# A graph attention and mixture-of-experts kernel: ScalarE makes z and GpSimd the combine rows of twelve blocks, TensorE reads the second expert weights in place, and the result rows lie tile-contiguous

## The chip, the core and the metric

The kernel runs on one core of a Trainium2 chip. The metric is the device time of one execution in microseconds (us). The engines are TensorE (PE, with its weight load PEld), VectorE (DVE), ScalarE (ACT), GpSimd (POOL) and SyncE (SP); each runs its own instructions in order and they meet at semaphores. A difference of about 0.2% is what a measurement of this kernel can tell from none.

## The reference, cut to what matters

```python
x = x + gnn(layernorm(x), adj)          # 3327 tokens of 128 values, adj 3327 x 3327, about 1% ones
x = x + ffn(layernorm(x))

def gnn(f, adj):
    Qn, Kn = cos_normalize(f @ Wq.T), cos_normalize(f @ Wk.T)
    att = softmax(where(adj > 0, Kn @ Qn.T, NEG), axis=1)
    prop = att @ f                       # rows without a neighbour keep f
    return 0.5 * prop + 0.5 * f

def ffn(z):                              # 64 experts, 128 -> 256 -> 128, two per token
    top, idx = top_k(z @ Wr + br, 2); gates = softmax(top)
    combine = zeros(T, 64).at[rows, idx].add(gates)
    return sum(combine[:, e:e+1] * (relu(z @ W1[e] + b1[e]) @ W2[e] + b2[e]) for e in range(64))
```

## The kernel before

The 3327 tokens are padded to 26 tiles of 128 and handled as 13 blocks of two tiles. There are four stages.

**Setup** makes the first layer norm, Q and K and their transposes.

**The attention loop** runs over the 13 blocks (`b`), and in each over 13 pairs of key tiles (`k`, `PAIRS`). For one pair PE makes a bank of 128 x 512 scores with the mask added (`scores`, L620 and L623), ACT takes the exponential twice, into float32 `p32` and float16 `phi` (`exps`, L853 and L854), DVE makes the low part `plo = p32 - phi` (`low`, L1009), and PE adds `phi` and `plo` times f to the accumulator (`accumulate`, L641 to L645). PE is three pairs ahead with its scores. DVE also turns the adjacency of the next block into a mask, in four pieces at k = 1, 5, 7 and 8 (`convert`, L948).

**Routing** of block e = b - 1 is threaded through block b by `route_step(e, k)` on each engine. At k = 0 DVE reads the softmax sums from the accumulator (`den`, `guard`), at 2 it makes the new x, at 3 its moments. POOL makes the residual of the block (L477, L483, L486), issues the four indirect DMAs that scatter the rows of the block before (`scatters`, L510; two tiles, two choices each), and then 1/std of the new x (`second_norm`, L491 and L493), writes the row destinations into the payload (L497), and copies z there (L502). At k = 6 DVE makes z = (x - mean)/std (L1063) for which it waits for L493 and L497. At 7 and 8 PE transposes z (L655) and multiplies it with the router (L661), at 9 DVE finds the two best experts, at 10 the one-hot rows (`oh`, `c_all`), at 11 the gates (L1015 to L1017) and the combine rows (`combine_rows`, L1020 and L1022), while PE makes the ranks (L668 and after), and at 12 DVE makes the positions (L1095 to L1101), which the scatters need. After block 12 its own routing runs alone, with matmuls of no use between (`stay_awake`, L562), and a table of 115 expert tiles (`table`) is made.

**The expert tiles**: 115 tiles of up to 128 rows, in a ring of 12 (`RING`; a turn is one round of it). SP loads a tile from `xs` (L387), PE transposes it (L730), multiplies with W1 (L738) and then with W2 (L751); DVE copies the weights of the tile's expert to `w1s` (L1177) and `w2s` (L1189), addressed by registers which it loads once per turn from the table; ACT and DVE do the two halves of the relu, ACT scales the result by the gate (L902), and POOL scatters it to `yt` with one indirect DMA (L543).

**The end**: SP loads `yt` in eight parts of at least 512 B rows (L398; row t*128 + p, so a partition's tiles lie far apart), DVE adds them to x (L1235), with the share of b2 between (L1224), and SP stores x (L405).

What sets the order is the code as written: each engine's block is in program order, and semaphores carry the dependences. Semaphore `pstep_s` counts POOL's steps in a block.

Of the kernel before, what the change touches and what calls it, by code (L numbers as in the profile page):

```python
# [23 lines left out]
P = 128  # L24
TILES = -(-N_TOK // P)
# [6 lines left out]
RING = 12  # L32
# [8 lines left out]
LOOP_LINKS = 30  # L41
# [7 lines left out]
def gnn_moe_program(nc, x_in, adj_in, wqk_in, wr_in, br_in, w1_in, w2_in, b2_in, out):  # L49
# [5 lines left out]
    with ExitStack() as ctx:  # L55
# [81 lines left out]
        r2 = sb("r2", [P, 2], fp32)  # L137
        zt = sb("zt", [P, 2, P], fp32)
# [27 lines left out]
        w2s = phi[:, 0:3, :].rearrange("p r n -> p (r n)").bitcast(fp32).rearrange("p (s n) -> p s n", s=3)  # L166
# [48 lines left out]
        ypad_s = sem("y_padding_made")  # L215
# [35 lines left out]
        cmb_s = sem("combine_made")  # L251
        rank_s = sem("ranks_made")
# [15 lines left out]
        w2s_s = sem("w2_picked")  # L268
# [37 lines left out]

        def wait_scattered(eng, it, c):
            if not isinstance(it, int) or it > 0:
                eng.wait_ge(ysc_s[c], it * 16)
# [21 lines left out]
        def _(sp):  # L331
# [6 lines left out]
            for s in range(2):  # L338
# [4 lines left out]
              .then_inc(padw_s, 16)  # L343

# [31 lines left out]
            sp.wait_ge(tab_s, 1)  # L376
            for c in range(2):
                sp.wait_ge(scat_s[c], 64 * (BLOCKS // 2 + (1 - c)))
            row_regs = entry_registers(sp, "row")

            def load_turn(it, n):
                for c0 in range(0, n, 4):
                    some = min(4, n - c0)
                    rows = load_entries(sp, row_regs[c0:], it * RING + (P + c0), some, XS_ROWS - P)
# [6 lines left out]
            for c in range(RING):  # L391
                sp.wait_ge(ysc_s[c], (TURNS + (c < REST)) * 16)
            sp.wait_ge(ypad_s, 1)
            for h, (t0, t1) in enumerate(CHUNKS):
                whole = min(t1, TILES - 1)
                for c in range(2):
                    src = yt[c * NPAD:(c + 1) * NPAD, :].rearrange("(t p) d -> p t d", p=P)
                    sp.dma_start(y_sb[c][:, t0:whole, :], src[:, t0:whole, :]).then_inc(y_in_s[h][c], 16)  # L398
                    if t1 == TILES:

                        sp.dma_start(y_sb[c][0:112, t1 - 1, :], src[0:112, t1 - 1, :]).then_inc(y_in_s[h][c], 16)
                        sp.dma_start(y_sb[c][112:127, t1 - 1, :], src[112:127, t1 - 1, :]).then_inc(y_in_s[h][c], 16)
# [7 lines left out]
        def _(pool):  # L410
# [37 lines left out]
            link(pool.iota(dest[:, :, :], [[NPAD, 2], [P, TILES]], base=0, channel_multiplier=1))  # L448
# [26 lines left out]
            def residual(e, hurry):  # L475
# [6 lines left out]
                pool.wait_ge(pstep_s, e * 4 + 1)  # L482
                pool.tensor_tensor(g_sb[:, 1], g_sb[:, 0], guard[:, :, None].to_broadcast([P, 2, D]), ALU.mult)\  # L483
                    .then_inc(pstep_s, 1)
                pool.wait_ge(pstep_s, e * 4 + 2)
# [791 lines left out]
```

## Time and profile before

| What | Value |
|---|---|
| Three runs: median (lowest to highest) | 545.0 us (544.25 to 545.55) |
| The profiled execution: time, span | 544.4 us, 542.5 us |
| Busy share of the span: PE, PEld, DVE, ACT, POOL | 89%, 79%, 77%, 62%, 51% |
| Mean granted TensorE clock | 0.969 of 2.4 GHz |
| Setup / attention loop / routing of block 12 / expert tiles / end | 0 to 58 / 58 to 348.5 / 348.5 to 369.5 / 369.5 to 523.5 / 523.5 to 542.5 us |

The span is the time from the first to the last instruction; 1.9 us lie outside it. In a timeline row the columns are the start in us, the duration in us, the engine, the line, the operation, output and input with partitions and elements, and the count; in brackets stands how long the engine idled before and what ended that. Matmuls are pipelined, so the durations of neighbouring matmuls overlap and the difference of starts tells the pace.

### The profile page before, as it was taken

Reading aid. Unit: us, or ns where it says so; the run is one execution under the profiler, and the core shown is the slowest. Engines: PE = TensorE matmul, PEld = TensorE weight load, DVE = VectorE, ACT = ScalarE, POOL = GpSimd, SP = SyncE. Lnnn points to the kernel's source line nnn. Section 1 sums busy time; section 2 is a strip of 40 time slices with the busy share of each in tenths; the row PEclk is TensorE's granted clock in tenths of the full one; section 3 lists DMA queues with packets and bytes.
Section 4 is the critical chain, followed back from the end, with each engine's and each line's share of the span. In section 5 each row is a group of like instructions: output and inputs, shape, how many; then the busy total and the mean of one; then the engine's idle time right before and its main releaser. Section 6 shows DMA issues by size and latency. Waiting matters only on the chain.

```text
span 542.5 us, 16908 instructions
## 1 busy us (share of the span) xinstructions
PE 481.6 (89%) x5307; PEld 428.1 (79%) x5307; DVE 416.3 (77%) x1167; ACT 338.1 (62%) x802; POOL 276.6 (51%) x345
## 2 busy tenths in 40 slices
PE   5764999999999999999999999978999999999970
PEld 4443799998898988889888899867888878888850
DVE  3897568888989888898888987864777666777626
ACT  3797666766656666666666657304777667777620
POOL 7896105335072451724517245162777777777740
PEclk8799799999999999999999999998999999999995
DMA  9990776564845548435263329413333333322139
GB/s 343 208 160 0 283 256 235 227 212 164 319 143 214 207 166 313 152 126 196 102 243 134 136 82 422 158 37 80 90 87 92 83 93 87 78 54 52 32 77 301
DMA packets 44555, 87.43 MB, mean 161 GB/s; under 512 B 6683, under 2 KB 36728, under 8 KB 39788
## 3 DMA queue, kind: packets, MB, share of 16 engines
q1 hardware_dynamic: 38668, 79.89, 45.9%
q0 software_dynamic: 5344, 6.91, 4.0%
q8 instruction: 18, 0.29, 0.2%
q10 hardware_dynamic: 512, 0.23, 0.1%
q14 instruction: 13, 0.11, 0.1%
HBM read 74.14 MB, written 16.96 MB: 168 GB/s over the span
## 4 chain that ended last, share of the span: by engine, by line
PE 40%; DVE 25%; issue 13%; POOL 10%; DMA 3%; DVEq 3%; ACT 3%; SPq 2%; POOLq 0%; ACTq 0%
PE score L623 8%; DVE plo L1009 6%; PE acc L738 4%; DVE big L948 4%; PE route L751 4%; PE score L751 4%; POOL xs L510 3%; PE acc L641 3%; PE acc L645 3%; PE score L620 3%; PE acc L643 3%; PE spare L738 3%; PE score L730 2%; POOL yt L543 2%; POOL w_sb L463 2%
## 5 line engine op out<-in xcount | busy, mean ns | idle before, releaser
L623 PE MATMUL score<-big 128*128 (+1 forms) x1014 | 159.2, 275 | 0.0
L853 ACT ACTIVATE p<-score 128x512 f32<-128x512 f32 x169 | 100.9, 597 | 77.2 <-PE score L623 60.0
L543 POOL DMA_INDIRECT yt<-big x115 | 112.6, 979 | 44.2 <-ACT big L902 26.5
L641 PE MATMUL acc<-fx,phi 128*128 128x129 f16 x676 | 124.6, 220 | 8.2 <-DVE plo L1009 8.2
L1009 DVE TENSOR_TENSOR plo<-p,phi 128x512 f16<-128x512 f32 x169 | 118.8, 709 | 13.9 <-ACT phi L854 9.7
L645 PE MATMUL acc<-fx,plo 128*128 128x129 f16 x676 | 124.8, 222 | 0.0
L643 PE MATMUL acc<-fx,phi 128*128 128x128 f16 x676 | 124.2, 219 | 0.0
L854 ACT ACTIVATE phi<-score 128x512 f16<-128x512 f32 x169 | 100.5, 595 | 0.0
L620 PE MATMUL score<-idm,big 128*128 128x128 bf16 x676 | 93.5, 220 | 0.0
L623 PEld LDWEIGHTS score<-big 128*128 128x128 f16 x1014 | 85.8, 99 | 4.1
L641 PEld LDWEIGHTS acc<-fx,phi 128*128 128x128 f16 x676 | 66.4, 98 | 20.9 <-DVE plo L1009 12.2
L483 POOL TENSOR_TENSOR g_sb<-g_sb,guard 128x256 f32<-128x256 f32 x12 | 7.4, 613 | 145.8 <-DVE guard L1031 145.8
L510 POOL DMA_INDIRECT xs<-pay,posi x52 | 66.1, 1272 | 15.2 <-issue 11.4
L643 PEld LDWEIGHTS acc<-fx,phi 128*128 128x128 f16 x676 | 65.4, 97 | 1.2
L645 PEld LDWEIGHTS acc<-fx,plo 128*128 128x128 f16 x676 | 65.9, 98 | 0.0
L620 PEld LDWEIGHTS score<-idm,big 128*128 128x128 bf16 x676 | 61.0, 100 | 4.4
L948 DVE TENSOR_SCALAR big<-big 128x1664 bf16<-128x1664 int32 x52 | 64.1, 1232 | 0.0
L751 PE MATMUL route<-phi,p 128*128 128x128 f32 x228 | 36.0, 281 | 8.3 <-DVE phi L1189 7.3
L1177 DVE COPY p<-w_sb 128x258 f32 x115 | 39.0, 340 | 4.8 <-issue 0.9
L1183 DVE TENSOR_SCALAR p<-score,p 128x128 f32<-128x128 f32 x57 | 19.9, 350 | 26.9 <-PE acc L738 15.5
L890 ACT ACTIVATE p<-score 128x128 f32<-128x128 f32 x115 | 31.2, 271 | 13.8 <-PE score L730 13.1
L751 PEld LDWEIGHTS route<-phi,p 128*128 128x128 f32 x228 | 30.4, 194 | 10.0 <-DVE phi L1189 7.5
(156 smaller groups left out, 868.7 us busy)
## 6 DMA issues: line engine op xcount, KB each, us to landing
big<-adj_in SPq DMA_DIRECT2D x26, 1664.0 KB, 7.0
w_sb<-w_in SPq DMA_DIRECT2D x8, 1032.0 KB, 9.8
big<-xs SPq DMA_DIRECT2D x115, 65.0 KB, 1.8
xs<-padrow SPq DMA_DIRECT2D x1, 4160.0 KB, 31.4
big<-w_in SPq DMA_DIRECT2D x1, 3328.0 KB, 10.3
w_sb<-yt SPq DMA_DIRECT2D x4, 512.0 KB, 6.2
yt<-big POOLq DMA_INDIRECT x115, 2.2
big<-w_in SPq DMA_DIRECT2D x1, 1664.0 KB, 14.5
```

Of the source, the lines that this page charges most:

```text
L510: pool.indirect_dma_start(out=xs[:, :], out_offset=bass.IndirectOffsetOnAxis(ap=posi[:, odd, t, c:c + 1], axis=0), in_=pay[:, odd, t, c, : ...
L543: pool.indirect_dma_start(out=yt[:, :], out_offset=bass.IndirectOffsetOnAxis(ap=xg[:, c, D:D + 1].bitcast(i32), axis=0), in_=ys[:, c, :], ...
L620: mm(o[:, P * i:P * i + P], mask[odd][:, i, cols], idm[:, :], start=(j == 0 and i == 0), stop=False, skip_group_check=True)
L623: last = mm(o, qk[:, a, cols], qk[:, c, ds(b * 256, 256)], start=False, stop=(n == 2 and j == 1), skip_group_check=True)
L641: mm(acc[odd][:, i, 0:D + 1], phi[:, r, w], fx[:, t, D:FXC], start=(t == 0 and i == 0), stop=False, skip_group_check=True)
L643: mm(acc[odd][:, i, 0:D], phi[:, r, w], fx[:, t, 0:D], start=False, stop=False, skip_group_check=True)
L645: last = mm(acc[odd][:, i, 0:D + 1], plo[:, r, w], fx[:, t, D:FXC], start=False, stop=(t == TILES - 1), skip_group_check=True)
L751: last = mm(yp[c % 2][:, 0:D], ht[:, c % 2, h, :], w2s[:, c % 3, P * h:P * h + P], start=(h == 0), stop=(h == 1))
L853: A(p32[:, r, :], score[r][:, :], ACT.Exp)
L854: A(phi[:, r, :], score[r][:, :], ACT.Exp).then_inc(exp_s, 1)
L948: return V.tensor_scalar(mask[odd][:, s, cols], raw[:, s, cols], 0.0, 1.0, ALU.is_gt, ALU.subtract)
L1009: V.tensor_tensor(plo[:, r, :], p32[:, r, :], phi[:, r, :], ALU.subtract).then_inc(lo_s, 1)
```

## The change

- ScalarE makes z of blocks 0 to 11 (x times 1/std plus -mean/std) at k = 6, and POOL makes the two small inputs `nmean` and `nshift`; VectorE keeps z of block 12.
- POOL makes the combine rows of blocks 0 to 11 behind the payload copy, in place of VectorE at k = 11.
- POOL issues the scatters of the block before in two halves: tile 0 ahead of `second_norm`, tile 1 behind the destinations.
- TensorE reads W2 where it lies, addressed by registers that it loads once per turn; the copy to `w2s` and its waits are gone from VectorE. PE's waits for the table and for all of W2 stand ahead of its first tile.
- Result rows go to p*26 + t in place of t*128 + p, so a chunk of a partition is contiguous (2 to 4 KB); the one padding row is written early by two small DMAs, and the memset at the end is gone.
- SP loads its first four table entries ahead of the wait for the scatters; PE makes 48 in place of 36 idle matmuls ahead of the first tile.

The diff, cut to its core:

```diff
-LOOP_LINKS = 30
+LOOP_LINKS = 26
+PSTEPS = 6
...
+            for c in range(2):
+                sp.dma_start(yt[c * NPAD + N_TOK:(c + 1) * NPAD, :], padrow[0:NPAD - N_TOK, 0:D])\
+                  .then_inc(ypad_s, 16)
...
             sp.wait_ge(tab_s, 1)
+            row_regs = entry_registers(sp, "row")
+            first = load_entries(sp, row_regs, P, 4, XS_ROWS - P)
             for c in range(2):
                 sp.wait_ge(scat_s[c], 64 * (BLOCKS // 2 + (1 - c)))
-            row_regs = entry_registers(sp, "row")
...
-                    src = yt[c * NPAD:(c + 1) * NPAD, :].rearrange("(t p) d -> p t d", p=P)
+                    src = yt[c * NPAD:(c + 1) * NPAD, :].rearrange("(p t) d -> p t d", t=TILES)
...
-            link(pool.iota(dest[:, :, :], [[NPAD, 2], [P, TILES]], base=0, channel_multiplier=1))
+            link(pool.iota(dest[:, :, :], [[NPAD, 2], [1, TILES]], base=0, channel_multiplier=TILES))
...
-            def second_norm(e, odd):
+            def second_norm(e, odd, hurry):
...
+                if not hurry:
+                    pool.tensor_scalar(nmean[:, :], mv2[:, :, 0], -1.0, None, ALU.mult).then_inc(pstep_s, 1)
...
+                if not hurry:
+                    pool.wait_ge(r2_s, e + 1)
+                    pool.tensor_tensor(nshift[:, :], nmean[:, :], r2[:, :], ALU.mult).then_inc(nsh_s, 1)
...
+            def combine_rows(e, odd):
+                at_once(pool)
+                pool.wait_ge(gates_s, e + 1)
+                pool.tensor_tensor(g_sb[:, 1].rearrange("p t (c n) -> p t c n", c=2), oh[:, :, :, :],
+                                   pay[:, odd, :, :, D + 1:ROW].to_broadcast([P, 2, 2, N_EXP]), ALU.mult)\
+                    .then_inc(pstep_s, 1)
+                pool.wait_ge(pstep_s, (e + 1) * PSTEPS)
+                pool.tensor_tensor(comb[:, ds(e * 2, 2), :], g_sb[:, 1, :, 0:N_EXP], g_sb[:, 1, :, N_EXP:D], ALU.add)\
+                    .then_inc(cmb_s, 1)
...
                 residual(e, hurry)
-                if behind and not hurry:
-                    scatters(e - 1, 1 - odd)
-                second_norm(e, odd)
+                if behind:
+                    scatters(e - 1, 1 - odd, (0,))
+                second_norm(e, odd, hurry)
...
+                destinations(e, odd)
+                if behind:
+                    scatters(e - 1, 1 - odd, (1,))
                 payload(e, odd)
-                if hurry:
-                    scatters(e - 1, 1 - odd)
+                if not hurry:
+                    combine_rows(e, odd)
...
-            stay_awake(*idle, 36)
+            stay_awake(*idle, 48)
...
-                pe.wait_ge(w2s_s, it * RING + (c + 1))
...
-                    last = mm(yp[c % 2][:, 0:D], ht[:, c % 2, h, :], w2s[:, c % 3, P * h:P * h + P],
+                    last = mm(yp[c % 2][:, 0:D], ht[:, c % 2, h, :], w2_sb[:, ds(e * HID + P * h, P)],
...
-            def route_step(e, k):
+            def route_step(e, odd, k):
+                if k == 6 and not (isinstance(e, int) and e == BLOCKS - 1):
+                    act.wait_ge(nsh_s, e + 1)
+                    act.wait_ge(pstep_s, e * PSTEPS + 5)
+                    for t in range(2):
+                        last = A(pay[:, odd, t, 0, 0:D], x_sb[:, ds(e * 2 + t, 1), :].rearrange("p o d -> p (o d)"),
+                                 ACT.Identity, scale=r2[:, t:t + 1], bias=nshift[:, t:t + 1])
+                    last.then_inc(z_s, 1)
...
-                if k == 6:
+                if k == 6 and last_block:
                     dve.wait_ge(r2_s, e + 1)
...
                     gate_values(e, odd)
-                    if not last_block:
-                        combine_rows(e, odd)
...
-            def pick_w2(it, c, e):
-                if not isinstance(it, int) or it * RING + c >= 3:
-                    dve.wait_ge(yp_s, it * RING + c)
-                V.tensor_copy(w2s[:, c % 3, :], w2_sb[:, ds(e * HID, HID)]).then_inc(w2s_s, 1)
```

POOL in one block of the attention loop, before (`g_sb` is the residual's scratch, `ve` and `r` lead to 1/std, `pay` is the payload whose rows the DMAs scatter):

```order
L486 TENSOR_TENSOR g_sb<-g_sb,x_sb 128x256
L510 DMA xs<-pay,posi 221184x130 [waits payload_made,positions_made,constants_made]
L510 DMA xs<-pay,posi 221184x130 x3
L491 TENSOR_SCALAR ve<-mv 128x2 [waits moments_made,constants_made]
L492 REGISTER_ALU
L493 TENSOR_TENSOR r<-ve,m_half 128x2 [waits pool_route_step]
L525 REGISTER_ALU [waits constants_made]
L497 ISA [waits rows_scattered0]
L497 COPY pay<-dest 128x4
L502 COPY pay<-pay 128x2x128 [waits z_made,constants_made]
```

and after:

```order
L537 DMA xs<-pay,posi 221184x130 [waits payload_made,positions_made,constants_made]
L537 DMA xs<-pay,posi 221184x130
L501 TENSOR_SCALAR ve<-mv 128x2 [waits moments_made,constants_made]
L503 TENSOR_SCALAR nmean<-mv 128x2
L504 REGISTER_ALU
L505 TENSOR_TENSOR r<-ve,m_half 128x2 [waits pool_route_step]
L508 TENSOR_TENSOR nshift<-nmean,r 128x2 [waits rstd2_made]
L552 REGISTER_ALU [waits constants_made]
L512 ISA [waits rows_scattered0]
L512 COPY pay<-dest 128x4
L537 DMA xs<-pay,posi 221184x130 [waits payload_made,positions_made,constants_made]
L537 DMA xs<-pay,posi 221184x130
```

Two of four scatters now stand behind 1/std and the destinations, and two small operations came in.

PE at one expert tile in the loop over turns, before (`score<-id,big` is the transpose, `acc<-p` the product with W1, `route<-phi,p` that with the copied W2):

```order
L730 MATMUL score<-id,big 128x128 [waits tile_transposed_copied,tile_loaded3]
L733 REGISTER_ALU
L738 MATMUL acc<-p 128x128 [waits hidden0_activated,hidden1_activated,w1_picked,tile_transposed_copied]
L738 MATMUL acc<-p 128x128
L751 MATMUL route<-phi,p 128x128 [waits hidden1_activated,results_copied11,hidden0_activated,w2_picked]
L751 MATMUL route<-phi,p 128x128
```

and after:

```order
L760 MATMUL score<-id,big 128x128 [waits tile_transposed_copied,tile_loaded3]
L763 REGISTER_ALU
L768 MATMUL acc<-p 128x128 [waits hidden0_activated,hidden1_activated,w1_picked,tile_transposed_copied]
L768 MATMUL acc<-p 128x128
L780 ISA [waits results_copied11,hidden1_activated,hidden0_activated]
L780 MATMUL route<-big,p 128x128
L780 ISA
L780 MATMUL route<-big,p 128x128
```

The wait for the picked W2 is gone, and ahead of each matmul with W2 stands a register operation (ISA) that makes its address.

## Rows read from the trace of the kernel before

**Rows 1.** PE timeline: the first rank matmul of routing, k = 11 of four blocks
```profile
99.81 0.19 PE L668 MATMUL route<-c_all,tri 128*128 128x64 bf16 x1
...
121.42 0.19 PE L668 MATMUL route<-c_all,tri 128*128 128x64 bf16 x1
...
325.28 0.20 PE L668 MATMUL route<-c_all,tri 128*128 128x64 bf16 x1
...
346.11 0.19 PE L668 MATMUL route<-c_all,tri 128*128 128x64 bf16 x1
```
**Rows 2.** PE timeline: accumulations that came late
```profile
115.58 0.23 PE L641 MATMUL acc<-fx,phi 128*128 128x129 f16 x1 [0.20 <-DVE plo L1009]
...
239.66 0.22 PE L641 MATMUL acc<-fx,phi 128*128 128x129 f16 x1 [0.71 <-DVE plo L1009]
...
347.81 0.23 PE L641 MATMUL acc<-fx,phi 128*128 128x129 f16 x1 [0.70 <-DVE plo L1009]
```
**Rows 3.** DVE timeline, attention loop
```profile
103.29 0.16 DVE L1030 TENSOR_SCALAR den<-acc 128x2 f32<-128x2 f32 x1 [0.40 <-PE acc L645]
...
249.43 0.60 DVE L1063 TENSOR_SCALAR pay<-x_sb,mv,r 128x128 f32 x2 [1.51 <-POOL pay L497]
...
258.53 0.42 DVE L1020 TENSOR_TENSOR ohg<-oh,pay 128x256 f32<-128x256 f32 x1
...
259.32 0.69 DVE L1009 TENSOR_TENSOR plo<-p,phi 128x512 f16<-128x512 f32 x1
...
262.64 0.95 DVE L1009 TENSOR_TENSOR plo<-p,phi 128x512 f16<-128x512 f32 x1
```
**Rows 4.** Who waited for whom: total us, times, longest
```profile
DVE pay L1063 <- POOL pay L497: 19.0, 12, 2.4
...
DVE x_sb L1235 <- DMA w_sb<-yt: 7.1, 4, 6.1
```
**Rows 5.** POOL timeline, attention loop and the routing of block 12
```profile
262.43 0.61 POOL L483 TENSOR_TENSOR g_sb<-g_sb,guard 128x256 f32<-128x256 f32 x1 [10.72 <-DVE guard L1031]
...
360.76 0.97 POOL L510 DMA_INDIRECT xs<-pay,posi  x1 [0.64 <-issue]
```
**Rows 6.** Line 843, the Identity of setup on ACT: ns min/median/max
```profile
L843 ACT ACTIVATE w_sb<-x_sb,w_sb x13: 481/491/494, 6.3 to 46.4; 128x128 f32<-128x128 f32 x13
```
**Rows 7.** DVE timeline, routing of block 12
```profile
359.75 0.16 DVE L1101 TENSOR_TENSOR posi<-pos,padx 128x4 int32<-128x4 f32 x1
```
**Rows 8.** Chain that ended last, 340 to 376 us: start us, us, what
```profile
366.92 0.52 SPq L324
```
**Rows 9.** PE timeline, first and early expert tiles
```profile
363.48 4.10 PE L562 MATMUL acc<-fx,id 128*128 128x256 f16 x36
369.51 0.33 PE L730 MATMUL score<-id,big 128*128 128x128 f32 x1 [1.93 <-DMA big<-xs]
...
377.62 0.61 PE L751 MATMUL score<-phi,p 128*128 128x128 f32 x4
...
378.63 0.61 PE L751 MATMUL route<-phi,p 128*128 128x128 f32 x4
```
**Rows 10.** POOL timeline: second result scatter; line 543: all, ns, first and last start
```profile
376.32 0.97 POOL L543 DMA_INDIRECT yt<-big  x1 [1.34 <-ACT big L902]
...
L543 POOL DMA_INDIRECT yt<-big x115: 969/972/1077, 374.0 to 521.4; - x115
```
**Rows 11.** Register work: ns min/median/max
```profile
L623 PEldq FUSED_REGOPS  x30: 46/53/65, 102.1 to 323.0; - x30
...
L324 DVEq TENSOR_LOAD <-plo x11: 623/1109/1195, 364.5 to 505.6; - x11
```
**Rows 12.** Windows: us, then each engine busy (x), PEclk, DMA share, GB/s
```profile
372.00:374.00 2.00, 1.94 (x10) 1.67 (x9) 0.57 (x3) 1.02 (x4) 0.00 (x0) 0.50 0.48 111
...
529.00:530.00 1.00, 0.00 (x0) 0.00 (x0) 0.49 (x2) 0.00 (x0) 0.00 (x0) 0.50 1.21 288
...
538.00:539.00 1.00, 0.00 (x0) 0.00 (x0) 0.90 (x2) 0.00 (x0) 0.00 (x0) 0.50 1.02 418
```

More of the change, by code:

```diff
@@ L304, in expert_tiles, with load_results @@
             turn(TURNS, REST)
+        def load_results(eng):
+            for k in range(RING):
+                eng.wait_ge(ysc_s[k], (TURNS + (k < REST)) * 16)
+            for h, (t0, t1) in enumerate(CHUNKS):
+                for c in range(2):
+                    src = yt[c * NPAD:(c + 1) * NPAD, :].rearrange("(p t) d -> p t d", t=TILES)
+                    eng.dma_start(y_sb[c][:, t0:t1, :], src[:, t0:t1, :]).then_inc(y_in_s[h][c], 16)
         def wait_scattered(eng, it, c):
@@ L343, in _ @@
               .then_inc(padw_s, 16)
+            for c in range(2):
+                sp.dma_start(yt[c * NPAD + N_TOK:(c + 1) * NPAD, :], padrow[0:NPAD - N_TOK, 0:D])\
+                  .then_inc(ypad_s, 16)
             W1P = N_EXP * W1C // 8
@@ L383, in load_turn @@
                     some = min(4, n - c0)
-                    rows = load_entries(sp, row_regs[c0:], it * RING + (P + c0), some, XS_ROWS - P)
+                    if isinstance(it, int) and it == 0 and c0 == 0:
+                        rows = first
+                    else:
+                        rows = load_entries(sp, row_regs[c0:], it * RING + (P + c0), some, XS_ROWS - P)
                     for c in range(c0, c0 + some):
@@ L389, in _ @@
             expert_tiles(sp, load_turn)
[L391 to L396, printed above, removed]
-                    src = yt[c * NPAD:(c + 1) * NPAD, :].rearrange("(t p) d -> p t d", p=P)
[L398 to L402, printed above, removed]
+            sp.wait_ge(hp_s, FTILES + 2)
+            sp.wait_ge(w1s_s, FTILES)
+            sp.wait_ge(ypad_s, 32)
+            load_results(sp)
             for h, (t0, t1) in enumerate(CHUNKS):
@@ L502, in payload, with scatters @@
                 pool.tensor_copy(pay[:, odd, :, 1, 0:D], pay[:, odd, :, 0, 0:D]).then_inc(pay_s, 1)
-            def scatters(e, odd):
+            def combine_rows(e, odd):
[7 more added lines that the diff above has]
+                    .then_inc(cmb_s, 1)
+            def scatters(e, odd, tiles=(0, 1)):
                 at_once(pool)
@@ L507, in scatters @@
                 pool.wait_ge(pay_s, e + 1)
-                for t in range(2):
+                for t in tiles:
                     for c in range(2):
@@ L1212, in _ @@
             expert_tiles(dve, tiles_turn)
-            dve.wait_ge(hp_s, FTILES + 2)
-            dve.wait_ge(w1s_s, FTILES)
-            for c in range(2):
-                last = V.memset(y_sb[c][96:P, TILES - 1, :], 0.0)
-            last.then_inc(ypad_s, 1)
             def add_b2(h):
```

53 lines of the change are left out of this document (29 added, 24 removed).

## The prediction

> **What bounds the kernel now.** I read the windows first, then the chain that ended last, then timelines of the places they name. There are three regimes.
>
> In the attention loop PE is busy nearly all the time, yet not evenly: the rank matmuls of routing come once a block, and their distance is the block's length [rows 1]. The first distance is 121.42 - 99.81 = 21.61 us. The nine after it, up to 325.28, take 203.86, that is 22.65 each. PE does the same work in each, so about 1.3 us a block are waits. The rows that end them name DVE's low parts: 0.71 us at the start of a block, 0.70 at the end of the last [rows 2]. DVE is late for two reasons. At k = 6 it stands idle for POOL, 1.51 us in the block shown and 19.0 us in twelve blocks, because 1/std and the destinations stand behind four scatters on POOL; then it makes z in 0.60 us [rows 3, 4]. At k = 11 the combine rows hold the next low part by 259.32 - 258.53 = 0.79 us [rows 3]. The early block shows what the kernel does when DVE is not late: there DVE waited 0.40 us for PE at k = 0 [rows 3], and PE lost only the 0.20 us of idle time after the z wait [rows 2].
>
> In the expert tiles POOL is the bound: from the second scatter at 376.32 to the last at 521.4 are 113 steps, 1.284 us each, with hardly a gap [rows 10]. PE needs 378.63 - 377.62 = 1.01 us for a tile [rows 9], so it has 0.27 to spare, and a ring of twelve ahead of POOL.
>
> At the end DMA and DVE share the bound: while the result rows come in, the queues move 288 GB/s, while the output goes out, 418 [rows 12]. DVE waited 7.1 us for the rows, 6.1 of them before the first, so 1.0 later [rows 4].
>
> **The change, part by part.** Everything is reckoned against the profiled execution (span 542.5, time 544.4) and then taken off the median of 545.0, which lies 0.6 above it.
>
> *DVE's relief in the loop.* Each of twelve blocks loses on DVE the wait (19.0 / 12 = 1.6), z (0.60) and the combine rows (0.79): 3.0 us, where DVE was behind PE's need by 1.3. So DVE should come to k = 0 ahead of PE and wait there for the accumulator, as in the early block. What stays is a chain at the start of a block (sums, low part, mask piece, low part, new x, low part) that fits into PE's pairs with about 0.1 to spare. The floor is a block of 21.2 us or so (21.61 less the 0.20 of idle time and what the late issue costs around it); the row itself gives 21.6 as the other end. I take 21.3, nearer to the floor, since the stall that made 21.61 followed the z wait which goes. First block 0.3, nine blocks 9 x 1.35 = 12.15, block 12 (346.11 - 325.28 = 20.83, one score bank fewer, one stall of 0.5) 0.45. Behind it the 0.70 idle of the last accumulation [rows 2] mostly goes, but DVE's positions then end later than PE, so I take 0.5. Sum 13.4. Ends: 21.6 a block gives 10.2; 21.1 gives 15.5; contention (below) could take it to 8.
>
> *z on ACT.* An Identity of 128 x 128 took 0.49 us [rows 6], so 1.0 for two. ACT idles more than that per block, and stands at k = 6 with three pairs of lead; the next exponentials come about 1.5 us later than now, which PE's lead of about 2 at that place covers. Cost taken: 0. If the cover is gone, it costs up to 0.5 a block, 6 in all.
>
> *POOL.* It gains two small operations ahead of z, an estimate of 0.3 each from 0.61 for 128 x 256 [rows 5], and the combine rows: 0.6 and up to 0.5. z no longer waits for two of the scatters. POOL sits idle for 10.72 us of a block waiting for `guard` [rows 5], which hides all of this. What is queued behind its new wait for the gates is the next block's first residual operation; the gates come about 2 us before `guard`, so it should just be done, and `u_s` has another 1.5 us of slack. Cost 0.
>
> *Contention of POOL with DVE.* A low part took 0.95 us beside a POOL operation and 0.69 otherwise [rows 3]. New POOL work of some 1.1 us a block can thus cost DVE about 0.3 to 0.5, out of 1.7 us that it is ahead; cost 0 taken, 0.4 a block as the other end. By the Trainium skill (GPSIMD Engine Reference, Key points) GpSimd shares its SBUF interfaces with VectorE and contends with instructions that read two SBUF inputs, and elementwise work is better left on VectorE. The row agrees on the contention; on the advice it would turn the move into a loss of the saving, the first rival below.
>
> *Routing of block 12.* z stays on DVE, but POOL now issues two scatters between the positions of block 11 and 1/std. From a releasing operation to a scatter's start are about 0.85 (359.91 to 360.76) [rows 5, 7], then two scatters of 1.28: 1/std comes about 0.3 late. The last four scatters start 0.85 after their positions already now, so having four fewer queued ahead of them gains nothing. Cost 0.3. SP's table load, 0.52 and some register arithmetic, is now hidden behind the scatters [rows 8]: the first tile could land over 0.5 sooner. But 36 idle matmuls took 4.10, so 48 take 5.5 and hold PE until 369.0, where it now starts at 369.51 [rows 9]: 0.5 is what is gained. Then PE's load of twelve registers, an estimate of 0.8 from 1.11 for DVE's sixteen [rows 11], lies ahead of its third transpose, while DVE drops one copy in that chain. The clock fell to 0.50 (1.2 GHz) in 372 to 374, after PE had idled 1.93 us for the tile [rows 9, 12]; with less idle time it may stay at 2.4, which would be worth up to 1.0, as the second scatter waited 1.34 where 0.30 is normal [rows 10]. I take 0.5 gained for all of this together with the 0.3 lost, ends -0.8 and +1.8.
>
> *The expert tiles.* DVE's copies go, but POOL sets the pace: gain 0. PE gets two register operations per tile, 0.05 to 0.07 each [rows 11]: 1.01 + 0.13 = 1.14, under 1.284, and 0.8 per turn of twelve tiles, 0.07 a tile. Still under: cost 0. The cover is 0.07 to 0.14 a tile wide; beyond it each 0.1 costs 11 us.
>
> *The end.* The memset and its wait go, worth nothing, and a first row of 2 to 4 KB pieces should come at 418 in place of 288 GB/s: a chunk of 512 KB in 1.25 in place of 1.82, the first add 0.6 sooner plus about 0.3 of shorter issue. DVE's other 1.0 of waiting goes, after which it is the bound (about 10 us of adds); SP, free sooner, stores promptly. Gain 1.9; ends 0.8 and 3.5. Here a rule speaks against it: the Trainium skill (DMA: Bandwidth & Descriptors, Specifications) has 512 B as the size from which a transfer runs at line rate, and the rows were 512 B already. The two windows differ by 45%, though one reads HBM and the other writes it. By the rule alone the end would gain 0.8, the third rival.
>
> Sum: 13.4 + 0.5 + 1.9 = 15.8. Median 545.0 - 15.8 = **529.2 us**.
>
> **Rivals.** (1) *The relief is partly given back*: POOL's work beside DVE, or z late on ACT, leaves a block at 21.9. Then the loop gives 0.75 x 9 + 1 = 8: 534.6. For it: the 0.95 row; against it: DVE is ahead by more than the loss. (2) *PE was the bound all along*, and DVE's lateness costs nothing: only the ends gain, 542.6. Against it: the two block lengths. (3) *The end stays at 288 GB/s*: 530.3. (4) *Slower*: a register-addressed W2 operand makes PE drain ahead of each of the two products. The price would be a matmul's 0.28 and the register operation, 0.33 each, 0.66 a tile; a tile then takes 1.67 and PE paces the stage: (1.67 - 1.28) x 115 = 45, 574. It turns the sign from 1.284 + 15.8 / 115 = 1.42 us a tile. Against it: PE made such register operations in the loop without a visible gap [rows 11]. That the change does not do what it says I see only as (2).
>
> **How the numbers follow.** Forecast 0.66 (own range 526 to 532.5), (1) 0.16, (3) 0.10, (2) 0.03, (4) 0.05. The range, 525 to 536, takes in the forecast with its bounds, (1) and (3), and leaves out (2) and (4) and the far tails. A measurement of this kernel can tell about 0.2%, 1.1 us. Faster 0.94, same 0.01, slower 0.05.
>
> **What would show it.** In the profile after: rank matmuls 21.2 to 21.4 apart; DVE idle at k = 0 for PE, and none for POOL at k = 6; low parts no longer the releaser of long PE waits; about 12 us less of the loop. Result scatters still 1.28 apart, 113 of them, and a PE tile of 1.1 to 1.2. The queues near 400 GB/s when the result rows come in, and DVE nearly without a gap there. Wrong would be: a block of 21.9 or more, a scatter gap that ACT or PE ends throughout, or a first add as late behind the last scatter as now.

## The result, and the profile after

The changed kernel takes 539.8 us (median of four runs, 538.6 to 540.8) against 545.3 of the kernel before (544.3 to 545.8, four runs): a ratio of 0.990, 95% interval 0.9875 to 0.9926. It is faster, by 5.5 us where 15.8 were forecast, and the time lies above the range. The profiled execution has a span of 536.6 us, 5.9 less than before. Cut at the same events as the forecast:

| Stretch | before | after | gained | forecast |
|---|---|---|---|---|
| start to the first rank matmul (mostly setup) | 99.81 | 98.71 | 1.1 | 0 |
| eleven blocks, first to twelfth rank matmul | 246.30 | 243.15 | 3.15 | 12.9 |
| to the second result scatter (end of the loop, routing of block 12, first tiles) | 30.21 | 30.11 | 0.1 | 1.0 |
| 113 steps of the expert tiles | 145.10 | 144.91 | 0.2 | 0 |
| last result scatter to the end | 21.08 | 19.72 | 1.4 | 1.9 |

The first line is no effect of the change: in the kernels of this study, whose setups are alike, it lay between 97.75 and 100.01. The missing time is in the loop.

PE timeline of the kernel after, the first rank matmul of three blocks, which answers to [rows 1]:

```profile
98.71 0.19 PE L698 MATMUL route<-c_all,tri 128*128 128x64 bf16 x1
...
321.55 0.20 PE L698 MATMUL route<-c_all,tri 128*128 128x64 bf16 x1
...
341.86 0.19 PE L698 MATMUL route<-c_all,tri 128*128 128x64 bf16 x1
```

The ten intervals up to 321.55 take 222.84, and those from the second block on are 22.2 to 22.4 where 21.3 was forecast and 22.65 stood before. Who waited for whom in the kernel after (total us, times, longest), against [rows 4]:

```profile
DVE plo L1049 <- ACT phi L887: 40.4, 25, 3.0
...
ACT pay L894 <- POOL pay L512: 31.8, 12, 2.7
...
PEld acc L671 <- DVE plo L1049: 11.0, 35, 0.6
...
DVE x_sb L1261 <- DMA w_sb<-yt: 6.1, 1, 6.1
...
PEld score L650 <- ACT phi L887: 1.9, 6, 0.3
```

DVE no longer waits for POOL at k = 6 (19.0 us before). In its place ACT waits there, 31.8 / 12 = 2.65 us a block, and DVE's low parts wait for the exponentials behind it, 40.4 us in all (9.7 before). The wait changed engine and grew. One block shows how. The POOL timeline of after, from 1/std to the destinations:

```profile
264.34 0.50 POOL L501 TENSOR_SCALAR ve<-mv 128x2 f32<-128x2 f32 x1 [0.44 <-DVE mv L1099]
264.91 1.41 POOL L503 TENSOR_SCALAR nmean<-mv 128x2 f32<-128x2 f32 x1
266.41 1.07 POOL L505 TENSOR_TENSOR r<-ve,m_half 128x2 f32<-128x2 f32 x1
267.55 0.19 POOL L508 TENSOR_TENSOR nshift<-nmean,r 128x2 f32<-128x2 f32 x1
267.73 0.19 POOL L512 COPY pay<-dest 128x4 int32 x1
```

The ACT timeline of after, the last exponential of k = 5, z, and the next exponential:

```profile
264.72 0.59 ACT L887 ACTIVATE phi<-score 128x512 f16<-128x512 f32 x1
268.05 0.88 ACT L894 ACTIVATE pay<-x_sb,nshift,r 128x128 f32 x2 [2.74 <-POOL pay L512]
268.84 0.57 ACT L886 ACTIVATE p<-score 128x512 f32<-128x512 f32 x1
```

And the DVE timeline of after over the same stretch (`big` is a mask piece, `plo` a low part), which answers to [rows 3]:

```profile
264.09 1.26 DVE L1049 TENSOR_TENSOR plo<-p,phi 128x512 f16<-128x512 f32 x2
265.27 1.02 DVE L988 TENSOR_SCALAR big<-big 128x1664 bf16<-128x1664 int32 x1
266.20 0.68 DVE L1049 TENSOR_TENSOR plo<-p,phi 128x512 f16<-128x512 f32 x1
...
269.93 0.69 DVE L1049 TENSOR_TENSOR plo<-p,phi 128x512 f16<-128x512 f32 x1 [2.71 <-ACT phi L887]
```

From the start of `ve` to the end of the destinations are 3.6 us, for operations on two or four values a partition; before, the three of them took about 1.2 behind the scatters. ACT was ready for z at 268.05 - 2.74 = 265.31 and got it 2.7 later. Its exponentials stand behind z in program order, so DVE is idle for 2.71 us, nearly the 3.0 of which it was relieved, and is late again at the end of the block. In the block shown PE's weight loads wait 1.3 us for low parts, in five places of up to 0.60, and once 0.32 us for an exponential to free a bank for the scores; the rows of PEld above are the same waits over the whole run.

### The profile page after: what moved, and what is told of

Same layout as the page of the kernel before. It is cut to its first block, busy times and chain, and to the rows that moved or that the text cites. A ratio compares the mean times of both kernels' runs of the same rounds, so it can differ in the third digit from the quotient of the medians.

```text
span 536.6 us, 16904 instructions
## 1 busy us (share of the span) xinstructions
PE 482.6 (90%) x5319; PEld 428.7 (80%) x5320; DVE 378.5 (71%) x1002; ACT 342.5 (64%) x826; POOL 316.6 (59%) x393
## 4 chain that ended last, share of the span: by engine, by line
PE 47%; DVE 20%; issue 13%; POOL 10%; ACT 4%; DMA 3%; DVEq 1%; POOLq 0%; SPq 0%; ACTq 0%
PE score L653 9%; DVE plo L1049 5%; PE acc L768 5%; PE score L780 4%; PE route L780 4%; PE acc L671 4%; PE acc L675 3%; PE score L650 3%; PE acc L673 3%; DVE big L988 3%; PE spare L768 3%; PE score L760 3%; POOL w_sb L473 2%; PE score L768 2%; POOL nmean L503 2%
## 5 line engine op out<-in xcount | busy, mean ns | idle before, releaser
L653 PE MATMUL score<-big 128*128 (+1 forms) x1014 | 157.1, 273 | 0.0
L1049 DVE TENSOR_TENSOR plo<-p,phi 128x512 f16<-128x512 f32 x169 | 120.5, 719 | 41.8 <-ACT phi L887 40.4
L650 PEld LDWEIGHTS score<-idm,big 128*128 128x128 bf16 x676 | 59.9, 99 | 5.8 <-ACT phi L887 1.9
L988 DVE TENSOR_SCALAR big<-big 128x1664 bf16<-128x1664 int32 x52 | 60.7, 1168 | 0.0
L524 POOL TENSOR_TENSOR g_sb<-oh,pay 128x256 f32<-128x256 f32 x12 | 11.4, 950 | 67.7 <-DVE pay L1057 67.7
L760 PE MATMUL score<-id,big 128*128 128x128 f32 x115 | 32.8, 285 | 11.0 <-issue 10.1
L1223 DVE TENSOR_SCALAR p<-score,p 128x128 f32<-128x128 f32 x57 | 20.0, 351 | 25.0 <-PE score L768 21.1
L768 PE MATMUL acc<-p 128*128 128x128 f32 x232 | 37.0, 282 | 0.1
```

Of the source, the lines that this page charges most:

```text
L650: mm(o[:, P * i:P * i + P], mask[odd][:, i, cols], idm[:, :], start=(j == 0 and i == 0), stop=False, skip_group_check=True)
L653: last = mm(o, qk[:, a, cols], qk[:, c, ds(b * 256, 256)], start=False, stop=(n == 2 and j == 1), skip_group_check=True)
L768: last = mm(hp[c % 2][h][:, 0:P], w1s[:, c % 2, P * h:P * h + P], xt[:, c % 2, :], start=True, stop=True)
L988: return V.tensor_scalar(mask[odd][:, s, cols], raw[:, s, cols], 0.0, 1.0, ALU.is_gt, ALU.subtract)
L1049: V.tensor_tensor(plo[:, r, :], p32[:, r, :], phi[:, r, :], ALU.subtract).then_inc(lo_s, 1)
```

## The experiments

I started with two theories. **A**: z on ACT is what costs, because its inputs come late from POOL and ACT's exponentials stand behind it. **B**: POOL's new work beside DVE stretches DVE's operations. Later runs split A further. The stages of their profiled executions are in one table behind the runs.

### z one step later on ScalarE (z7)

```diff
-                if k == 6 and not (isinstance(e, int) and e == BLOCKS - 1):
+                if k == 7 and not (isinstance(e, int) and e == BLOCKS - 1):
```

> ScalarE makes z at k = 7 in place of k = 6, behind one more pair of exponentials; nothing else differs from the kernel after. Theory A (the wait for POOL's 1/std, which stood on VectorE, now stands on ScalarE, 2.7 us a block, and holds the exponentials of pair 7, so VectorE is late again at k = 7 and at the next block's start): the wait is hidden, VectorE no longer idles 2.7 us for pair 7, blocks fall from 22.35 us to 21.5 or less, 10 us faster than the kernel after, about 530. Theory B (POOL's combine rows and the residual's first operation now run beside VectorE's positions at the end of a block and stretch them, by 0.5 to 0.6 us): the block length stays near 22.2 to 22.35 whatever ScalarE waits for, 538 to 540.

Measured: 535.5 us (535.2 to 536.5), ratio 0.984 (0.981 to 0.987). ACT's wait falls from 2.74 to 2.13 and a block to 21.99, but now PE is late. First the ACT timeline of this kernel:

```profile
266.53 0.88 ACT L894 ACTIVATE pay<-x_sb,nshift,r 128x128 f32 x2 [2.13 <-POOL pay L512]
```

Then its PE timeline, the transpose of z:

```profile
267.46 0.44 PE L685 MATMUL route<-id,pay 128*128 128x128 f32 x2 [0.45 <-ACT pay L894]
```

The direction is as A says, the size is not (about 530 was expected): with z's inputs this late somebody waits at either place tried, ACT at k = 6, ACT and PE at k = 7.

### Combine rows back on VectorE, z still on ScalarE (comb_back)

```diff
                     gate_values(e, odd)
+                    if not last_block:
+                        combine_last_rows(e, odd)
...
-                if not hurry:
-                    combine_rows(e, odd)
```

> The combine rows of blocks 0 to 11 go back to VectorE at k = 11; z stays on ScalarE at k = 6. Theory A: VectorE, late already because the exponentials were held, gets 0.75 us more a block; blocks 22.6 to 22.8, 543 to 545. Theory B: what VectorE gets (0.75) is about what the contention took (0.6), so blocks of 22.3 to 22.5, 539 to 541, and the positions operation takes 0.16 us again in place of 0.66.

Measured: 554.8 us (553.1 to 556.3), ratio 1.020 (1.016 to 1.024): slower than the kernel before. Waits in this kernel:

```profile
DVE plo L1047 <- ACT phi L885: 42.2, 24, 3.0
ACT pay L892 <- POOL pay L512: 32.6, 12, 3.1
PEld acc L669 <- DVE plo L1047: 24.8, 62, 1.1
```

DVE stands idle 3.5 us a block for exponentials and has no slack left for 0.8 us of its own; 62 loads of weights wait for low parts, where 35 did in the changed kernel. Moving the combine rows to POOL therefore saved 15 us here. It hid much of what z cost. Both theories missed this time by far (543 to 545 and 539 to 541 were expected): a block grew by 1.3 us for 0.8 us of DVE's work, and why it grew by more than that work is not shown.

### z back on VectorE (z_back)

```diff
-                if k == 6 and not (isinstance(e, int) and e == BLOCKS - 1):
-                    act.wait_ge(nsh_s, e + 1)
...
-                    last.then_inc(z_s, 1)
...
-                    pool.tensor_scalar(nmean[:, :], mv2[:, :, 0], -1.0, None, ALU.mult).then_inc(pstep_s, 1)
...
-                    pool.tensor_tensor(nshift[:, :], nmean[:, :], r2[:, :], ALU.mult).then_inc(nsh_s, 1)
...
-                if k == 6 and last_block:
+                if k == 6:
```

> z of all blocks on VectorE at k = 6, nmean and nshift gone; the combine rows stay on POOL and the scatters stay split two and two. Theory A: with only two scatters ahead of it and without nmean, 1/std should be there when VectorE comes (about 9 us into the block), no wait on either engine, exponentials not held: blocks of 21.6 to 21.9 despite z's 0.6 us on VectorE, 531 to 535. Theory B: VectorE has 0.6 us more to do and the same contention: blocks 22.4 to 22.7, 541 to 544.

Measured: **529.2 us** (528.2 to 530.1), ratio 0.972 (0.969 to 0.975). PE timeline, first rank matmuls:

```profile
99.83 0.19 PE L693 MATMUL route<-c_all,tri 128*128 128x64 bf16 x1
...
313.11 0.19 PE L693 MATMUL route<-c_all,tri 128*128 128x64 bf16 x1
```

A block is (313.11 - 99.83) / 10 = 21.33 us, the 21.3 of the prediction and better than the 21.6 to 21.9 expected of this run, with POOL's combine rows beside DVE as in the changed kernel. So one edit of the change, z on ACT with the two small POOL operations that feed it, costs 10.6 us of time and 9.6 us of the eleven blocks. Theory B is not the cause of the missing gain.

### Both back on VectorE (both_back)

The edits of z_back and of comb_back together; the scatters stay in two halves:

```diff
-                if k == 6 and last_block:
+                if k == 6:
...
+                    if not last_block:
+                        combine_last_rows(e, odd)
```

> z and the combine rows both back on VectorE; the split scatters, W2 read in place, the row layout and SP's order stay. Theory A: the split of the scatters alone takes most of VectorE's 1.6 us wait away; blocks 21.9 to 22.3, 535 to 539. Theory B: the same block length or better, 21.8 to 22.2, since all new POOL work beside VectorE is gone. Against the kernel before, whose blocks took 22.65, both say faster; together with z_back it prices the combine rows on each engine.

Measured: 532.5 us (531.4 to 533.3), ratio 0.979 (0.976 to 0.982). With z on DVE the combine rows on POOL are worth 3.4 us, not 15. The run came out faster than A expected (535 to 539), and its blocks alternate between about 21.35 and 21.75 us.

### nmean on VectorE, z on ScalarE (lean)

```diff
+                    if not last_block:
+                        link(last)
+                        last = V.tensor_scalar(nmean[:, :], mv2[:, :, 0], -1.0, None, ALU.mult)
                     last.then_inc(mv_s, 1)
...
-                if not hurry:
-                    pool.tensor_scalar(nmean[:, :], mv2[:, :, 0], -1.0, None, ALU.mult).then_inc(pstep_s, 1)
```

> The changed kernel (539.8 us), but DVE makes nmean behind the moments, so POOL's chain from the moments to ScalarE's z is 1/std, its product with nmean and the destinations, one operation (0.50 to 1.41 us beside DVE's mask conversion) shorter. Theory A (z on ScalarE costs what POOL's small operations make it late): z comes about 1.4 earlier, ScalarE waits 1.3 in place of 2.7 a block, a block falls from about 22.2 to 21.7 and the time to 534 (532.5 to 536). Rival (ScalarE has no room at k = 6 however early its inputs are): the block stays over 22 and the time at 538 or more.

Measured: 532.9 us (531.8 to 533.3), ratio 0.979 (0.975 to 0.983). One operation on 128 x 2 values, moved off POOL, gives back 7 us of the 10.6. The time is the one expected and the wait is not: ACT waits 24.6 / 12 = 2.05 us a block where 1.3 was expected. Waits in this kernel:

```profile
ACT pay L892 <- POOL pay L510: 24.6, 12, 2.1
```

The 1.41 us did not go with `nmean`, they passed to the next operation. The POOL timeline of this kernel:

```profile
259.35 0.54 POOL L501 TENSOR_SCALAR ve<-mv 128x2 f32<-128x2 f32 x1 [0.65 <-DVE nmean L1100]
259.97 1.41 POOL L503 TENSOR_TENSOR r<-ve,m_half 128x2 f32<-128x2 f32 x1
```

And DVE's conversion beside it:

```profile
260.33 1.02 DVE L986 TENSOR_SCALAR big<-big 128x1664 bf16<-128x1664 int32 x1
```

POOL's operation ends at 261.38, DVE's conversion at 261.35. In the changed kernel it was 266.32 and 266.29. That is so in other blocks too. All twelve of `nmean` in the changed kernel, in ns as lowest/median/highest:

```profile
L503 POOL TENSOR_SCALAR nmean<-mv x12: 218/1412/1414, 87.0 to 331.5; 128x2 f32<-128x2 f32 x12
```

Eleven of them took 1.41 us and ended with a conversion; the one that met none took 0.22. That suggested the next run.

### The second mask piece one step later (conv6)

```diff
-            def body(b, odd, routed=True, counted=True, conv=(1, 5, 7, 8)):
+            def body(b, odd, routed=True, counted=True, conv=(1, 6, 7, 8)):
```

> The changed kernel (539.8 us), but DVE converts its second mask piece at k = 6 in place of 5. In three traces the POOL operation that ran when DVE's conversion at k = 5 started took 1.41 us and ended with it within 0.05. If the conversion holds POOL's small operation: nmean under 0.6 and the power 0.7 to 0.8 in place of 1.41 and 1.07, z's inputs 1.0 to 1.5 earlier, ScalarE waits 1.3 in place of 2.7, a block near 21.7, 534 to 535.5 us. If the low parts or POOL itself make them long: 538 or more, and both operations as long as before.

Measured: 539.2 us (537.9 to 540.5), ratio 0.990 (0.987 to 0.994), no gain. The number was missed, and the trace says why. The POOL timeline of this kernel:

```profile
264.81 0.51 POOL L503 TENSOR_SCALAR nmean<-mv 128x2 f32<-128x2 f32 x1
265.41 1.95 POOL L505 TENSOR_TENSOR r<-ve,m_half 128x2 f32<-128x2 f32 x1
267.44 0.20 POOL L508 TENSOR_TENSOR nshift<-nmean,r 128x2 f32<-128x2 f32 x1
```

And DVE's conversion beside it:

```profile
266.30 1.03 DVE L988 TENSOR_SCALAR big<-big 128x1664 bf16<-128x1664 int32 x1
```

`nmean` falls from 1.41 to 0.51, as expected. The conversion, now a microsecond later, catches the power instead: it takes 1.95 and ends at 267.36, the conversion at 267.33. The whole chain is as long as in the changed kernel. So the conversion can hold either of these small POOL operations until it is done; I had moved it by too little. It does not hold every operation of POOL. In the changed kernel, at the start of the same block, the residual's last step was under way when a conversion started. First POOL:

```profile
259.88 0.94 POOL L496 TENSOR_TENSOR g_sb<-g_sb,x_sb 128x256 f32<-128x256 f32 x1 [0.18 <-POOL g_sb L493]
```

And DVE:

```profile
260.17 1.55 DVE L988 TENSOR_SCALAR big<-big 128x1664 bf16<-128x1664 int32 x1
```

There POOL's operation took its usual time and the conversion 1.55 in place of 1.02. What decides which of the two engines waits is not shown.

### The two together (lean_conv6), and nmean on VectorE with z at k = 7 (lean7)

Both have the edit of lean; to it lean_conv6 adds the first line below and lean7 the second:

```diff
+            def body(b, odd, routed=True, counted=True, conv=(1, 6, 7, 8)):
...
+                if k == 7 and not (isinstance(e, int) and e == BLOCKS - 1):
```

> nmean on DVE and the second mask piece at k = 6 together, z on ScalarE at k = 6. Theory A with the conversion as its cause: the chain from the moments to z is 1.0 shorter once more, ScalarE waits about 1.0 in place of 2.05, a block of 21.3 to 21.5, 530.5 us (529.5 to 532). Rival (the conversion only moves its 1 us of DVE time to a place where low parts are needed): 532.9 or more.

> As the kernel with nmean on DVE (532.9 us), but ScalarE makes z at k = 7 in place of 6, one pair (1.6 us) later. Of its wait of 2.05 a block about 0.5 stays; z then comes about 1.1 after the earliest possible, and TensorE, which needs it at its own k = 7, waits for it by 0.1 to 0.3. Theory A: a block of 21.3 to 21.5, 530 us (529 to 531.5). Rival (TensorE waits for z as much as ScalarE saves, as in the first kernel at k = 7, where it was 0.6): 532.5 or more.

Measured: lean_conv6 528.6 us (527.2 to 531.1), ratio 0.971 (0.966 to 0.976); lean7 528.5 us (527.4 to 529.5), ratio 0.971 (0.967 to 0.976). Both loops have blocks of 21.32, the block of z_back. Waits in lean7:

```profile
DVE plo L1047 <- ACT phi L885: 16.7, 30, 1.7
...
ACT pay L892 <- POOL pay L510: 5.4, 11, 0.9
```

In lean7 ACT's wait fell from 2.65 to 0.45 a block. In lean_conv6 more of it is left:

```profile
ACT pay L892 <- POOL pay L510: 17.5, 12, 2.1
```

These 17.5 / 12 = 1.46 us a block (1.0 was expected) cost nothing either, where the 2.05 of lean made a block 0.4 longer: so a wait of some 1.5 us is covered here and one of 2 is not. Both times lie under the expected ranges. z on ScalarE is free if its inputs are there soon enough. It is also worth nothing over z on DVE, since PE sets a block of 21.3 either way; the three kernels at 528.5 to 529.2 can't be told apart.

### All four scatters ahead of 1/std, z on VectorE (unsplit)

```diff
-                if behind:
-                    scatters(e - 1, 1 - odd, (0,))
+                if behind and not hurry:
+                    scatters(e - 1, 1 - odd)
```

> As the kernel with z back on DVE (529.2 us), but all four scatters of the block before stand ahead of 1/std again. Theory A (DVE's waits for POOL at k = 6 are what made blocks long): DVE waits again 1.5 us a block there, of the lateness of 1.3 only the 0.8 of the combine rows stays gone, a block of 21.8, 534.5 us (532 to 537). Rival (the combine rows alone were the lateness): 529 to 530.

Measured: 532.0 us (531.7 to 533.0), ratio 0.977 (0.973 to 0.980). Waits in this kernel:

```profile
DVE pay L1093 <- POOL pay L507: 18.8, 12, 2.2
```

The old wait is back in full (19.0 before), yet a block is only 0.3 longer, where I expected 0.5. Without the 0.8 us of combine rows DVE nearly catches up by itself. The time is at the edge of A's range (532 to 537).

### Result rows laid out as before (oldrows)

```diff
-                    src = yt[c * NPAD:(c + 1) * NPAD, :].rearrange("(p t) d -> p t d", t=TILES)
+                    src = yt[c * NPAD:(c + 1) * NPAD, :].rearrange("(t p) d -> p t d", p=P)
...
-            link(pool.iota(dest[:, :, :], [[NPAD, 2], [1, TILES]], base=0, channel_multiplier=TILES))
+            link(pool.iota(dest[:, :, :], [[NPAD, 2], [P, TILES]], base=0, channel_multiplier=1))
```

> As the kernel with z back on DVE (529.2 us), but the result rows lie at t*128 + p again, so they are loaded in pieces of 512 B. If the size of the piece sets the rate: loads at about 290 in place of 415 GB/s, first add 0.6 later and waits between the adds again, 530.6 us (530.0 to 531.5). If 512 B are enough: 529.2, within 0.4.

Measured: 530.7 us (529.6 to 532.3), ratio 0.975 (0.971 to 0.979). The times alone don't separate it well from z_back, the traces do. Windows while the first result rows come in (us, then PE, PEld, DVE, ACT and POOL busy, granted clock, DMA share, GB/s), of oldrows:

```profile
514.00:515.00 1.00, 0.00 (x0) 0.00 (x0) 0.95 (x1) 0.00 (x0) 0.00 (x0) 0.50 1.21 294
515.00:516.00 1.00, 0.00 (x0) 0.00 (x0) 0.52 (x1) 0.00 (x0) 0.00 (x0) 0.50 1.21 291
```

And of z_back:

```profile
514.00:515.00 1.00, 0.00 (x0) 0.00 (x0) 0.43 (x1) 0.00 (x0) 0.00 (x0) 1.00 1.00 410
515.00:516.00 1.00, 0.00 (x0) 0.00 (x0) 0.90 (x2) 0.00 (x0) 0.00 (x0) 0.67 1.04 426
```

292 GB/s in pieces of 512 B, 418 in pieces of 2 to 4 KB, and the waits of DVE between the adds are back. The stretch behind the last scatter is 21.49 against 18.86.

### W2 copied again (w2copy)

```diff
-                    last = mm(yp[c % 2][:, 0:D], ht[:, c % 2, h, :], w2_sb[:, ds(e * HID + P * h, P)],
+                    last = mm(yp[c % 2][:, 0:D], ht[:, c % 2, h, :], w2s[:, c % 3, P * h:P * h + P],
...
+                V.tensor_copy(w2s[:, c % 3, :], w2_sb[:, ds(e * HID, HID)]).then_inc(w2s_s, 1)
```

> As the kernel with z back on DVE (529.2 us), but DVE copies W2 for each tile again and PE reads the copy, without register loads and register operations on PE. If POOL's scatters pace the tiles: pitch 1.28, and only the start differs (PE's register load of 0.9 gone, a copy of 0.3 to 0.5 on DVE come): 529.2 within 0.6. If PE's register work costs something in the tiles: faster by 1 us or more. If DVE's copies do: slower by 1 us or more.

Measured: 528.5 us (526.8 to 530.0), ratio 0.970 (0.966 to 0.975), the same as z_back. The tiles take 144.8 us with the copy and 145.1 without. W2 in place takes 115 copies from DVE and gains nothing, since POOL sets the pace.

### All of them by stage

Stretches of the profiled executions, in us:

| Kernel | eleven blocks | to the second result scatter | tiles | end | time (median) |
|---|---|---|---|---|---|
| before | 246.3 | 30.2 | 145.1 | 21.1 | 545.3 |
| after | 243.2 | 30.1 | 144.9 | 19.7 | 539.8 |
| z7 | 240.1 | 29.5 | 145.0 | 19.9 | 535.5 |
| comb_back | 257.1 | 30.1 | 145.1 | 19.3 | 554.8 |
| z_back | 233.6 | 29.6 | 145.1 | 18.9 | 529.2 |
| both_back | 235.3 | 30.7 | 145.2 | 18.8 | 532.5 |
| unsplit | 236.5 | 30.5 | 145.3 | 18.9 | 532.0 |
| lean | 237.2 | 30.3 | 145.2 | 19.5 | 532.9 |
| conv6 | 242.9 | 30.2 | 145.0 | 19.0 | 539.2 |
| lean7 | 233.5 | 29.2 | 145.1 | 19.6 | 528.5 |
| lean_conv6 | 233.5 | 30.3 | 144.8 | 19.7 | 528.6 |
| oldrows | 233.6 | 29.6 | 145.4 | 21.5 | 530.7 |
| w2copy | 233.6 | 30.0 | 144.8 | 20.1 | 528.5 |

In the eleven blocks the two scatters behind the destinations alone gain 11.0 (before to both_back), the combine rows on POOL alone 9.8 (before to unsplit), the two together 12.7 (z_back). They relieve the same engine, so they don't add; PE's floor takes the rest. z on ScalarE then gives 9.6 of it back. The kernels of this table ran beside the kernel before in four groups whose medians for it were 544.5 to 545.4, so differences under about 1 us between groups mean little.

## Why the prediction was wrong, point by point

**What bounds the kernel.** Right. DVE was behind PE by about 1.3 us a block, and the floor of 21.2 to 21.6 is real: three different kernels stop at 21.32.

**DVE's relief, 13.4.** Right as a term of its own, and never reached by the changed kernel. Without z on ACT the eleven blocks gain 12.7 where 12.9 were forecast. With it they gained 3.15. The 3.0 us of relief a block counted z's 0.60 as well, and z_back reaches the floor with z on DVE: that part of the relief was not needed.

**z on ACT, cost taken 0, other end 6.** This is the step that failed; it cost 9.6 in the blocks, beyond even the far end. The operation itself was sized well (0.88 for the pair, 1.0 taken, from [rows 6]). Three things around it were not:

- *When each engine needs z.* ACT runs ahead of DVE. After `ve` starts, ACT is ready for z 0.97 us later (265.31 - 264.34), DVE in z_back 2.46 later (258.39 to 260.85, rows below). Inputs that just suit DVE are 1.5 us late for ACT. The prediction counted ACT's three pairs of lead as a cover; the lead is what made ACT come too early.
- *What stands behind the waiting instruction.* The next exponentials were to come 1.5 late. They came 3.53 after ACT was free (265.31 to 268.84), the wait and z; the pair before had waited 0.98 for its scores, so they were about 2.6 late, an estimate, and every low part needs them. PE's lead of about 2 didn't cover that.
- *POOL's small operations, an estimate of 0.3 each.* `nmean` took 1.41 in eleven blocks of twelve, and 1/std 1.07 where it had taken 0.72. The estimate scaled a 128 x 256 operation [rows 5] down to 128 x 2 and left out what DVE does beside it, the conversion above all.

The POOL timeline of z_back, `ve`:

```profile
258.39 0.49 POOL L501 TENSOR_SCALAR ve<-mv 128x2 f32<-128x2 f32 x1 [0.45 <-DVE mv L1087]
```

And its DVE timeline, z, for which it did not wait:

```profile
260.85 0.60 DVE L1093 TENSOR_SCALAR pay<-x_sb,mv,r 128x128 f32 x2
```

**POOL, cost 0.** The 10.72 us of idle time [rows 5] was taken to hide all that POOL gained. It hides the combine rows, which come into it. It does not hide `nmean` and `nshift`, which lie in the chain from the moments to z, ahead of the idle time. Idle time covers only what is free to move into it.

**Contention.** Weighed in one direction, POOL slowing DVE. There the value taken held: the combine rows on POOL gain 1.75 in the blocks although their product takes 0.95 there and 0.42 on DVE [rows 3]. The other direction, DVE holding POOL, was left out and belongs to the failed step. The Trainium skill (GPSIMD Engine Reference, Specifications) states that GpSimd's SBUF interfaces are shared with VectorE and that contention comes with VectorE instructions of two SBUF inputs or in a 2-port mode. The traces of lean and conv6 agree that the engines contend, with 1.41 and 1.95 us for 128 x 2 values; the conversion has one input and makes 1664 elements in 1.02 us, where a low part makes 512 in 0.68, and whether it runs in such a mode no run here shows. The prediction also weighed the advice of the Trainium skill (GPSIMD Engine Reference, Key points) to leave elementwise work on VectorE. For one operation the traces agree, 0.42 us on DVE against 0.95 on POOL; for the kernel the combine rows do not bear it out, since both_back, which follows the advice, is slower than z_back by 3.4 us.

**Routing of block 12 and start of the tiles, 1.0 with the last accumulation.** Measured 0.1. The two scatters ahead of 1/std were put at 0.3; PE's wait for z rose from 0.89 to 1.66, by 0.8. PE timeline of after:

```profile
349.66 0.44 PE L685 MATMUL route<-id,pay 128*128 128x128 f32 x2 [1.66 <-DVE pay L1105]
350.57 1.12 PE L691 MATMUL route<-wr,zt 128*128 128x64 f32 x4 [0.47 <-ACT zt L899]
...
365.78 0.30 PE L760 MATMUL score<-id,big 128*128 128x128 f32 x1 [0.50 <-DMA big<-xs]
...
368.04 0.30 PE L760 MATMUL score<-id,big 128*128 128x128 f32 x1 [0.88 <-issue]
```

Windows of after:

```profile
350.00:352.00 2.00, 1.53 (x8) 1.31 (x8) 0.21 (x1) 0.38 (x1) 1.55 (x3) 0.58 0.10 33
352.00:354.00 2.00, 2.00 (x12) 1.46 (x11) 1.70 (x11) 0.20 (x1) 0.00 (x0) 0.57 0.12 37
...
370.00:372.00 2.00, 1.98 (x17) 1.99 (x18) 1.29 (x5) 1.50 (x5) 1.00 (x2) 1.00 0.43 100
```

Behind that longer idle time the granted clock fell: 0.58 and 0.57 are the means of two windows, parts of which ran at the lower level (1.2 GHz), and the router's four matmuls took 1.12 where they had taken 0.66. In z_back PE waited 1.74 in the same place and the clock stayed at 1.00. Of the twelve changed kernels seven show the fall here, after waits of 1.17 to 1.75 us, and five do not, after waits of 1.21 to 1.74; what decides it is not shown. The stretch of this term took 30.0 to 30.7 us in the seven and 29.2 to 29.6 in four of the five (comb_back 30.1), so without the fall 0.6 to 1.0 of the forecast 1.0 comes. The other half went as forecast: with 48 idle matmuls the clock stays at 1.00 where it was 0.50 [rows 12], and from the first transpose to the second scatter are 6.19 us (365.78 to 371.97) in place of 6.81 [rows 9, 10]. PE's load of its registers is the 0.88 above, estimated as 0.8. SP's early table load was worth little: from the last scatter of payload to the first transpose are 4.78 us (361.00 to 365.78), before 4.93. POOL timeline of after, the last payload scatter and the second result scatter:

```profile
361.00 0.97 POOL L537 DMA_INDIRECT xs<-pay,posi  x1 [0.30 <-issue]
...
371.97 1.07 POOL L573 DMA_INDIRECT yt<-big  x1 [0.35 <-issue]
```

**The expert tiles, 0.** Right. All 115 result scatters of after:

```profile
L573 POOL DMA_INDIRECT yt<-big x115: 971/972/1088, 370.7 to 516.9; - x115
```

Their pace is that of [rows 10], and w2copy shows it from the other side.

**The end, 1.9.** Measured 1.4 in the changed kernel, and 2.6 between oldrows and z_back; with one and the same code this stretch lay between 18.8 and 20.1, so the term is as good as its measurement. The rate was right: 426 GB/s in place of 288 [rows 12]. DVE's 7.1 us of waiting in four places became 6.1 in one, the 1.0 forecast. The first add hardly moved: it starts 6.66 us behind the last scatter (516.88 to 523.54), before 6.84, so of the 0.9 forecast for it 0.2 came. The prediction named that as a sign of being wrong, and a block of 21.9 or more as another; both came. The rule of the Trainium skill (DMA: Bandwidth & Descriptors, Specifications) that 512 B suffice for line rate does not hold for these loads: 292 against 418 GB/s.

**The rivals.** The first, a relief partly given back with z late on ACT among its reasons, was the right kind and too mild: 21.9 a block against 22.2 to 22.4, 534.6 against 539.8. What was held against it, that DVE is ahead by more than the loss, was said of the wrong engine. That PE was the bound all along fell with z_back, the 288 GB/s at the end with the pair oldrows and z_back, and the drain at W2 with w2copy. Between the first rival and the second nothing stood, and the time fell there. The sign was right.

## What to carry to other kernels

Before a step moves to another engine, mark when that engine reaches it and when its inputs are there: an engine that runs ahead will wait, and everything behind in its program order waits with it; what its lead covers is free, here some 1.5 us. Price a tiny operation on POOL from a row in which DVE does beside it what it will do then: here 0.2 us became 1.4. It can go where no long conversion of DVE runs, or to the engine that made its input. Try the parts of a mixed change apart: here one part took back 10.6 us, twice what the whole change gained, and two good parts overlapped.

## What the runs showed that I had not expected

- A DVE conversion of 128 x 1664 int32 values to bf16 can hold a POOL operation on 128 x 2 values that is under way: `nmean` and the power end within 0.04 us of it, in eleven blocks each of after, lean and conv6 (1.41, 1.41 and mostly 1.95 us, where 0.2 and 0.7 are normal). Moving the conversion by one step only changes which operation is caught. z_back has the power held for 1.41 too and is none the slower, since DVE comes for z late enough. Larger POOL operations are not held, there the conversion takes longer (1.55 in place of 1.02).
- The same edit, the combine rows on POOL, is worth 15 us with z on ScalarE and 3.4 with z on VectorE.
- PE addresses W2 by registers at no visible cost; loading twelve registers costs it 0.88 us where nothing hides it.
- With four scatters ahead of 1/std DVE waits 18.8 us in all and loses only 3.0 of them in the blocks (unsplit to z_back).
